# Gated attention with a 4-bit FFN: weights decoded as two exact 16-bit products on GpSimd, and DMA transposes in pairs

## The chip, the cores and the metric

One Trainium2 chip, all eight cores. Each core works on its own half of one batch element's tokens and needs nothing from the others. The metric is the device time of the slowest core, in microseconds.

## The reference

The input is x of 4 x 1024 x 512. An attention block with 16 heads of 32 and a FFN of width 1408 are both applied to the layer-normalised x, and the result is x plus their gated product.

```python
xn = _layernorm(x, axis=-1)
s = _L0_attn_ref(xn, L0_attn_Wqkv, L0_attn_bqkv, L0_attn_Wo, L0_attn_bo)
g = _silu(_L0_ffn_ref(xn, L0_ffn_gate_up_packed, L0_ffn_gate_up_scales, L0_ffn_down_packed, L0_ffn_down_scales))
x = x + s * g
```

The FFN weights are 4-bit codes, eight to an int32, with one float16 scale for each output row and each group of 128 inputs:

```python
vals = _FP4_LUT[nib.astype(jnp.int32)].reshape(out_f, in_p * 8)
s = scales_f16.astype(jnp.float32).T
s_full = jnp.repeat(s, group_size, axis=1)
return vals * s_full
```

The FFN is `silu(gate) * up` through the down projection, then divided by the root mean square of its row. The attention has causal ALiBi scores and a softmax.

## The kernel before

All products run in float16 with both operands split: a high half, and a low half that holds the rest. A product of two split operands is three matmuls (high x high, high x low, low x high).

**The work.** A core has eight tiles of 128 keys and four of 128 queries. A prologue loads and normalises x, turns it on TensorE, and makes the values and the first group of queries and keys. The main loop has 66 steps. Each of the first 64 is one head and one query tile (four steps to a head, 256, 1024, 512 and 768 columns wide). In step s TensorE makes the scores of step s + 2, transposes the probabilities of step s - 1, multiplies those of step s - 2 by the values, and in between runs about two pieces of four matmuls of the FFN or of a later group of queries and keys (`PLAN[s]`). VectorE runs `masked_max(s + 1)` first, then the low halves of the transposed probabilities (L1009), then `read`s of finished items, `head_out`, the weight splits `w_to_lo` (L998) and a half of a `decode`. ScalarE runs the exponentials and the high halves. GpSimd runs the low halves of queries and keys (`qk_to_lo`, L565), the low halves of the hidden layer (`item("up", i)`, L602), and `head_out` (L590, L594). For an up item that ended before step s, VectorE makes the product in its step s, ScalarE the high half in its step s + 1, and GpSimd, in its own step s, waits for that.

**The decoding.** FFN weights come in nine batches (six of gate and up, three of down). VectorE turns the codes of one batch into fp8 numbers in `code_bits` with six operations in two halves of three (`decode(k, 0)` and `decode(k, 1)`, L1032 to L1045); `code_bits` has two places, so batch k waits until every row of batch k - 2 has been made from it. A batch has four rows (the last one three), 35 in all; row d is 128 x 512 weights (rows 20 to 23 are 128 x 256). For each row GpSimd multiplies the codes by the float32 scales into a float32 tile (`dec_scaled`, L577), ScalarE casts it to the high half (`dec_to_hi`, L881), and VectorE subtracts that for the low half (`dec_to_lo`, L1116). Both halves lie side by side in one of four places of `dec_rows`. SyncE then turns them by one DMA transpose into the weights (`turn_weights`).

**The order.** It is written out: rows 0 to 3 are in the prologue; row d of a later batch has a step in `dec_at`: rows 4 to 7 steps 2 to 5, rows 8 to 15 steps 8 to 15, rows 16 to 19 steps 22 to 25, rows 20 to 23 steps 29 to 32, rows 24 to 27 steps 34 to 37, rows 28 to 31 steps 39 to 42, and rows 32 to 34 steps 44 to 46. The product runs on GpSimd at the head of the step before `dec_at`, cast and subtraction in the step itself, and the transpose on SyncE one step later. Decodes are at steps 2 and 4 (batch 2), 6 and 8, 12 and 14, 16 and 18, 28 and 30, 33 and 35, 38 and 40 (batch 8). Their batches are needed by TensorE from step 11 (batch 1), 22, 33, 39, 45 and, for down, 48 on. SyncE's queue also carries the loads of each head's queries and keys (`load_heads`), 12 small transfers of which the first four need the high and low halves of the first items of a group.

## Time and profile before

| | |
|---|---|
| median of 3 runs | 259.15 us (257.85 to 272.6) |
| the profiled execution | 257.43 us, span of its slowest core 255.6 us |
| spans of the eight cores | 253.1 to 255.6 us |
| TensorE busy (modelled) | 239.0 us |
| VectorE busy | 207.5 us |
| ScalarE busy | 166.6 us |
| GpSimd busy | 108.2 us |

The span goes from the first to the last instruction of a core. Busy times of TensorE are modelled, since matmuls are pipelined. In the rows, PE is TensorE, DVE VectorE, ACT ScalarE, POOL GpSimd and SPq SyncE's queue of DMA issues. L577 is line 577 of the kernel; `x3` at the end of a timeline row says that three instructions were merged into it. An "idle before" in brackets is the time that the engine stood still ahead of the row, with what ended it.

### The profile page before, as it was taken

Reading aid. Unit: us, or ns where it says so; the run is one execution under the profiler, and the core shown is the slowest. Engines: PE = TensorE matmul, PEld = TensorE weight load, DVE = VectorE, ACT = ScalarE, POOL = GpSimd, SP = SyncE. Lnnn points to the kernel's source line nnn. Section 1 sums busy time; section 2 is a strip of 40 time slices with the busy share of each in tenths; the row PEclk is TensorE's granted clock in tenths of the full one; section 3 lists DMA queues with packets and bytes.
Section 4 is the critical chain, followed back from the end, with each engine's and each line's share of the span. In section 5 each row is a group of like instructions: output and inputs, shape, how many; then the busy total and the mean of one; then the engine's idle time right before and its main releaser. Section 6 shows DMA issues by size and latency. Waiting matters only on the chain.

```text
span 255.6 us, 5247 instructions; the slowest of 8 cores (253.1 to 255.6 us)
## 1 busy us (share of the span) xinstructions
PE 239.0 (93%) x1813; PEld 138.6 (54%) x1813; DVE 207.5 (81%) x448; ACT 166.6 (65%) x295; POOL 108.2 (42%) x122
## 2 busy tenths in 40 slices
PE   6889999599897988999999999999999999999993
PEld 2344444255563554566575655655666666666541
DVE  4669966658999999978989999999898668777245
ACT  2533565358897677867866896878676578678220
POOL 2016786105537362343540774626540340306683
PEclk9999999889999999999999999999999999999998
DMA  6998334426363636332463313574889320310004
GB/s 173 271 303 227 104 60 98 102 60 94 90 76 83 122 90 128 84 113 64 90 99 71 73 39 75 117 149 105 88 111 186 110 53 13 99 65 4 1 3 164
DMA packets 49803, 25.93 MB, mean 101 GB/s; under 512 B 38128, under 2 KB 44400, under 8 KB 49648
## 3 DMA queue, kind: packets, MB, share of 16 engines
q1 hardware_dynamic: 49776, 25.59, 45.8%
q8 instruction: 15, 0.25, 0.4%
q14 instruction: 12, 0.10, 0.1%
HBM read 9.58 MB, written 1.05 MB: 42 GB/s over the span
## 4 chain that ended last, share of the span: by engine, by line
PE 68%; DVE 16%; issue 6%; DMA 4%; ACT 3%; SPq 1%; DVEq 0%; ACTq 0%
PE work L677 40%; PE pt L669 12%; PE ops L764 5%; DVE pt_sb L1009 4%; PE longs L744 3%; DVE x_region L1116 3%; DMA h_region<-in_wqkv 3%; DVE scores_sb L1058 3%; PE longs L778 2%; PE shorts L744 2%; DMA wgu_sb<-x_region 1%; PE work L778 1%; PE shorts L778 1%; DVE code_bits L1040 1%; ACT tf L859 1%
## 5 line engine op out<-in xcount | busy, mean ns | idle before, releaser
L847 ACT ACTIVATE pt_sb<-pt 128x512 f16<-128x512 f32 (+1 forms) x96 | 46.9, 523 | 32.6 <-PE pt L669 32.2
L677 PE MATMUL work<-xT,wgu_sb 128*128 128x512 f16 x264 | 64.1, 384 | 2.7 <-DMA wgu_sb<-x_region 2.7
L1009 DVE SCALAR_TENSOR_TENSOR pt_sb<-pt,pt_sb 128x512 f16<-128x512 f32 (+1 forms) x96 | 54.6, 596 | 14.4 <-ACT pt_sb L847 14.1
L871 ACT ACTIVATE scores_sb<-scores_sb,mn 128x256 f32<-128x256 f32 (+1 forms) x64 | 53.1, 829 | 11.8 <-DVE mn L1058 11.4
L577 POOL TENSOR_TENSOR x_region<-code_bits,scales_f 128x512 f32<-128x512 fp8e5 (+1 forms) x35 | 36.6, 1052 | 28.5 <-DVE x_region L1116 25.1
L669 PE MATMUL pt<-ident,scores_sb 128*128 128x128 f32 x320 | 46.1, 274 | 0.9 <-DVE pt_sb L1009 0.6
L669 PEld LDWEIGHTS pt<-ident,scores_sb 128*128 128x128 f32 x320 | 37.1, 141 | 12.9 <-issue 5.3
L677 PEld LDWEIGHTS work<-xT,wgu_sb 128*128 128x128 f16 x264 | 24.2, 98 | 26.8 <-DVE vals L1074 3.1
L677 PE MATMUL work<-xT,wqkv_sb 128*128 128x512 f16 x144 | 34.2, 379 | 0.6 <-issue 0.6
L1058 DVE CUSTOM_DVE_ANT_0 scores_sb<-longs,dist 128x1024 f32<-128x1024 f32 (+1 forms) x32 | 34.6, 1082 | 0.0
L677 PE MATMUL work<-wqkv_sb,h_region 128*128 128x512 f16 x132 | 31.4, 379 | 0.0
L602 POOL TENSOR_TENSOR h_region<-th,h_region 128x512 f16<-128x512 f32 x11 | 13.0, 1183 | 43.2 <-ACT h_region L913 43.2
L764 PEld LDWEIGHTS ops<-vals,pt_sb 128*128 128x128 f16 x640 | 27.9, 97 | 4.6
L764 PE MATMUL ops<-vals,pt_sb 128*128 128x66 f16 x640 | 29.8, 193 | 0.0
L1116 DVE TENSOR_TENSOR x_region<-x_region 128x512 f16<-128x512 f32 (+1 forms) x35 | 27.6, 790 | 1.9 <-ACT x_region L881 1.9
L565 POOL TENSOR_TENSOR qk_nat<-tf,qk_nat 128x512 f16<-128x512 f32 x12 | 14.8, 1231 | 16.8 <-ACT qk_nat L866 16.8
L881 ACT CAST x_region<-x_region 128x512 f16<-128x512 f32 (+1 forms) x35 | 20.8, 594 | 0.9 <-POOL x_region L577 0.8
L677 PEld LDWEIGHTS work<-xT,wqkv_sb 128*128 128x128 f16 x144 | 13.3, 98 | 14.3 <-issue 0.8
L677 PE MATMUL work<-wqkv_sb,xT 128*128 128x512 f16 x84 | 18.9, 379 | 1.1 <-DVE xT L1007 1.1
L1058 DVE CUSTOM_DVE_ANT_0 scores_sb<-shorts,dist 128x256 f32<-128x256 f32 (+1 forms) x32 | 17.6, 548 | 2.9 <-PE shorts L744 2.9
L677 PEld LDWEIGHTS work<-wqkv_sb,h_region 128*128 128x128 f16 x132 | 12.0, 98 | 11.6
L744 PE MATMUL longs<-k,q 128*128 128x512 f16 x64 | 17.7, 359 | 0.3 <-DVE mn L1058 0.2
(79 smaller groups left out, 274.6 us busy)
## 6 DMA issues: line engine op xcount, KB each, us to landing
k<-qk_nat SPq DMA_DIRECT2D x64, 64.0 KB, 2.0
h_region<-in_wqkv SPq DMA_DIRECT2D x12, 256.0 KB, 8.4
q<-qk_nat SPq DMA_DIRECT2D x64, 32.0 KB, 1.8
x_region<-in_x SPq DMA_DIRECT2D x3, 512.0 KB, 9.4
x_region<-in_wo SPq DMA_DIRECT2D x1, 1024.0 KB, 7.4
x_region<-in_x SPq DMA_DIRECT2D x1, 1024.0 KB, 6.8
out<-x_region SPq DMA_DIRECT2D x4, 256.0 KB, 2.1
code_region<-in_gu_packed SPq DMA_DIRECT2D x1, 704.0 KB, 7.9
```

Of the source, the lines that this page charges most:

```text
L565: nc.gpsimd.tensor_tensor(qk_nat[:, buf, 1, cols], tf[:, i % 2, :], qk_nat[:, buf, 0, cols], ALU.subtract).then_inc(qk_lo, 1)
L577: nc.gpsimd.tensor_tensor(staged[:, d % 2, 0:dec_width(d)].rearrange("p (t n) -> p t n", n=P), made, scales, ALU.mult).then_inc(dec_made, 1)
L669: mm = nc.tensor.transpose(pt[u % 2][:, i * P:(i + 1) * P], source(i), ident[:, :])
L677: mm = nc.tensor.matmul(dst, *terms[i], start=(i == 0), stop=(i == n - 1))
L744: mm = nc.tensor.matmul(slots[s % 2][:, c:e], q4[:, h % 2, i * P:(i + 1) * P], k4[:, h % 2, c:e], start=True, stop=True)
L764: mm = nc.tensor.matmul(dst, pt_sb[:, place, c, b * P:(b + 1) * P], vals[:, t, h, :], start=(t == 0 and c == 0), stop=(t == 2 * i + 1 and ...
L847: nc.scalar.activation(dst, src, ACT.Copy, scale=scale).then_inc(unit_hi, 1)
L871: nc.scalar.activation(scores_of[n], scores_of[n], ACT.Exp, bias=mn[:, s % 4:s % 4 + 1], scale=-1.0).then_inc(exp_done, 1)
L881: nc.scalar.copy(dec_rows_of(d, 0), staged[:, d % 2, 0:dec_width(d)]).then_inc(dec_hi, 1)
L1009: nc.vector.scalar_tensor_tensor(out=dst, in0=src, scalar=scale, in1=hi, op0=ALU.mult, op1=ALU.subtract).then_inc(unit_lo, 1)
L1058: nc.vector.tensor_tensor_reduce(scores_of[n], slots[s % 2][:, 0:WIDTH[n]], dist[:, S - WIDTH[n]:S], -SLOPES[s // QT] / QK_SCALE ** 2, 3e3 ...
L1116: nc.vector.tensor_tensor(dec_rows_of(d, 1), staged[:, d % 2, 0:dec_width(d)], dec_rows_of(d, 0), ALU.subtract).then_inc(dec_lo[1], 1)
```

## The change

The scale of each group is cut to a short float16 (its last two bits cleared by a mask on VectorE, `cut_scales`), and what was cleared is kept as a second scale. A code times the short scale, and a code times the rest, both fit into float16 exactly. So both halves of a row are two products of the same codes, and no cast and no subtraction are needed: GpSimd makes both in one `tensor_tensor` over 128 x 2 x 4 x 128 elements with float16 output. Rows 1 and 3 of the prologue are made by ScalarE, in eight activations of 128 columns each with the scale as a per-partition operand. The staging tile goes.

The product moves from the head of step `dec_at` - 1 to the end of step `dec_at` on GpSimd, behind that step's items and `head_out`. It waits for the codes, for the scales and, from row 4 on, for the transpose of the pair that used its place.

SyncE turns two neighbouring rows with one DMA transpose (four for two rows where the batch is narrow), once both are made; the last row goes alone. In the prologue the transposes of rows 0 to 3 all come before the first load of heads. The order of the prologue changes in PROLOGUE, and on GpSimd the three low halves of the first queries and keys come after rows 0 and 2.

```diff
-                ("qk", 0), ("x", 6), ("x", 7), ("dec", 0), ("v", 4), ("dec", 1), ("qk", 1), ("dec", 2), ("qk", 2),
-                ("v", 5), ("dec", 3), ("v", 6), ("v", 7)]
+                ("qk", 0), ("x", 6), ("x", 7), ("dec", 0), ("dec", 1), ("v", 4), ("dec", 2), ("dec", 3), ("qk", 1),
+                ("qk", 2), ("v", 5), ("v", 6), ("v", 7)]
...
-    LO_BY_DVE = [True for d in range(DECS)]
+    MAKER = ['act' if d in (1, 3) else 'pool' for d in range(DECS)]
...
+        def dec_free(engine, d):
+
+            engine.wait_ge(codes, batch_of[d] + 1)
+            engine.wait_ge(scales_done, 1)
+            if d >= ROWS:
+                engine.wait_ge(dec_turned[d // 2 % (ROWS // 2)], turned_count(d - ROWS))
+            else:
+                engine.wait_ge(unit_full, unit["x", 3] + 1)
...
-                sp.wait_ge(*lo_made(d))
+                if not turned_at(d):
+                    return
+                low = d - d % 2
+                for e in range(low, d + 1):
+                    sp.wait_ge(*made(e))
...
-                sp.dma_start_transpose(turned.rearrange("p c (t f) -> p (c t) f", f=P),
-                                       dec_rows[d % ROWS].rearrange("p c n -> p (c n)")
-                                       ).then_inc(dec_turned[d % ROWS], 16)
-
-            turn_weights(0)
-            turn_weights(1)
+                a, e = low - first_dec[k], g + 1
+                turned = wgu_sb[:, k % RING, a:e, :, :] if kind == "gu" else wdn_sb[:, first + a:first + e, :, :]
+                sp.dma_start_transpose(turned.rearrange("p g c (t f) -> p (g c t) f", f=P),
+                                       row_region[:, low % ROWS * 1024:(low % ROWS + e - a) * 1024]
+                                       ).then_inc(turned_in, 16)
+
+            for d in range(first_dec[1]):
+                turn_weights(d)
             load_heads(0)
-            turn_weights(2)
-            turn_weights(3)
             load_heads(1)
...
+            def make_dec(d):
+                dec_free(pool, d)
+                no = dec_width(d) // P
+                nc.gpsimd.tensor_tensor(
+                    dec_rows[d % ROWS][:, :, 0:dec_width(d)].rearrange("p c (t n) -> p c t n", n=P),
+                    dec_codes(d).unsqueeze(1).broadcast_to([P, 2, no, P]),
+                    dec_scales(d).unsqueeze(3).broadcast_to([P, 2, no, P]), ALU.mult).then_inc(dec_made["pool"], 1)
...
-            nc.gpsimd.tensor_scalar(scales_f32[:, :], scales_in[:, :], DEC_SCALE, None, ALU.mult).then_inc(scales_done, 1)
-            dec_scaled(0)
-            dec_scaled(1)
-            qk_to_lo(0)
-            dec_scaled(2)
-            qk_to_lo(1)
-            dec_scaled(3)
-            qk_to_lo(2)
+            pool.wait_ge(scales_short, 1)
+            nc.gpsimd.tensor_scalar(scales_f32[:, 0, :], scales_cut[:, :], DEC_SCALE, None,
+                                    ALU.mult).then_inc(scales_short, 1)
+            nc.gpsimd.tensor_tensor(scales_f32[:, 1, :], scales_in[:, :], scales_cut[:, :],
+                                    ALU.subtract).then_inc(scales_short, 1)
+            pool.wait_ge(scales_short, 3)
+            nc.gpsimd.tensor_scalar(scales_f32[:, 1, :], scales_f32[:, 1, :], DEC_SCALE, None,
+                                    ALU.mult).then_inc(scales_done, 1)
+            for d in range(first_dec[1]):
+                if MAKER[d] == "pool":
+                    make_dec(d)
+            for i in range(3):
+                qk_to_lo(i)
...
-                if s - 1 in dec_at and not LO_BY_DVE[dec_at[s - 1]]:
-                    dec_to_lo(dec_at[s - 1])
-                if s + 1 in dec_at:
-                    dec_scaled(dec_at[s + 1])
                 for kind, i in ENDED[s]:
                     item(kind, i)
...
+                if s in dec_at and MAKER[dec_at[s]] == "pool":
+                    make_dec(dec_at[s])
...
+            def make_dec(d):
+                dec_free(act, d)
+                for c in range(2):
+                    for n in range(dec_width(d) // P):
+                        mm = nc.scalar.activation(dec_rows_of(d, c)[:, n * P:(n + 1) * P], dec_codes(d)[:, n, :],
+                                                  ACT.Copy, scale=dec_scales(d)[:, c, n:n + 1])
+                mm.then_inc(dec_made["act"], 1)
...
                 if k >= 2:
-                    dve.wait_ge(dec_made, first_dec[k - 1])
+                    for maker in sorted(set(MAKER)):
+                        if maker in MAKER[:first_dec[k - 1]]:
+                            dve.wait_ge(dec_made[maker], MAKER[:first_dec[k - 1]].count(maker))
...
-                if s in dec_at and LO_BY_DVE[dec_at[s]]:
-                    dec_to_lo(dec_at[s])
```

The calls of `dec_to_hi` on ScalarE and of `dec_to_lo` in VectorE's prologue go as well, and `cut_scales()` is called in that prologue ahead of `decode(0, 0)`.

## Rows read from the trace of the kernel before

**Rows 1.** The page: busy us of each engine, share of span, instructions.

```profile
PE 239.0 (93%) x1813; PEld 138.6 (54%) x1813; DVE 207.5 (81%) x448; ACT 166.6 (65%) x295; POOL 108.2 (42%) x122
```

**Rows 2.** Table of stretches: busy us (instructions) by engine, clock, DMA share, GB/s.

```profile
...
50.00:60.00 10.00, 10.00 (x67) 5.72 (x66) 6.15 (x15) 5.83 (x11) 0.69 (x1) 0.87 0.27 67
80.00:90.00 10.00, 9.80 (x82) 5.91 (x82) 10.00 (x21) 7.77 (x14) 5.16 (x7) 1.00 0.65 122
...
```

**Rows 3.** Timeline (start, us, engine, line): TensorE, then SyncE, loop start.

```profile
...
48.54 3.02 PE L677 MATMUL work<-xT,wgu_sb 128*128 128x512 f16 x8 [2.68 <-DMA wgu_sb<-x_region]
...
40.47 2.49 SPq L496 DMA_DIRECT2D k<-qk_nat  x4
43.00 3.54 SPq L514 DMA_TRANSPOSE wgu_sb<-x_region  x2
...
```

**Rows 4.** Chain that ended last, in order of time: start, us, what.

```profile
...
52.87 1.73 PE work L677 x8
...
```

**Rows 5.** Timeline of VectorE: 128x1024 masked maxima 5, 9, 13, 17, 41, 45.

```profile
...
61.97 1.21 DVE L1058 CUSTOM_DVE_ANT_0 scores_sb<-longs,dist 128x1024 f32<-128x1024 f32 x1
...
72.43 1.22 DVE L1058 CUSTOM_DVE_ANT_0 scores_sb<-longs,dist 128x1024 f32<-128x1024 f32 x1
...
87.68 1.21 DVE L1058 CUSTOM_DVE_ANT_0 scores_sb<-longs,dist 128x1024 f32<-128x1024 f32 x1
...
100.75 1.22 DVE L1058 CUSTOM_DVE_ANT_0 scores_sb<-longs,dist 128x1024 f32<-128x1024 f32 x1
...
168.44 1.22 DVE L1058 CUSTOM_DVE_ANT_0 scores_sb<-longs,dist 128x1024 f32<-128x1024 f32 x1
...
179.51 1.22 DVE L1058 CUSTOM_DVE_ANT_0 scores_sb<-longs,dist 128x1024 f32<-128x1024 f32 x1
...
```

**Rows 6.** Groups by shape: line, engine, operation, tiles, count | busy, mean ns.

```profile
...
L577 POOL TENSOR_TENSOR x_region<-code_bits,scales_f 128x512 f32<-128x512 fp8e5 x31 | 33.9, 1097 | 28.5 <-DVE x_region L1116 25.1 <-DVE code_bits L1045 3.4
...
L1116 DVE TENSOR_TENSOR x_region<-x_region 128x512 f16<-128x512 f32 x31 | 24.8, 800 | 1.4 <-ACT x_region L881 1.4
...
L565 POOL TENSOR_TENSOR qk_nat<-tf,qk_nat 128x512 f16<-128x512 f32 x12 | 14.8, 1231 | 16.8 <-ACT qk_nat L866 16.8
...
L847 ACT ACTIVATE pt_sb<-pt 128x256 f16<-128x256 f32 x32 | 12.2, 380 | 5.6 <-PE pt L669 5.4
...
L577 POOL TENSOR_TENSOR x_region<-code_bits,scales_f 128x256 f32<-128x256 fp8e5 x4 | 2.8, 706 | 0.0
...
```

**Rows 7.** Timeline of all engines, 32 to 36 us: decodes beside GpSimd.

```profile
...
32.66 1.61 POOL L565 TENSOR_TENSOR qk_nat<-tf,qk_nat 128x512 f16<-128x512 f32 x1
...
33.78 0.64 DVE L1032 TENSOR_SCALAR raised<-code_region 128x256 uint32<-128x256 uint32 x1
...
34.23 1.09 POOL L577 TENSOR_TENSOR x_region<-code_bits,scales_f 128x512 f32<-128x512 fp8e5 x1
...
34.34 1.13 DVE L1033 TENSOR_SCALAR code_bits<-code_region 128x256 uint32<-128x256 uint32 x1
...
```

**Rows 8.** Timeline of VectorE: first and last of eight L1116, steps 8 to 15.

```profile
...
77.35 1.65 DVE L1116 TENSOR_TENSOR x_region<-x_region 128x512 f16<-128x512 f32 x1
...
100.15 0.68 DVE L1116 TENSOR_TENSOR x_region<-x_region 128x512 f16<-128x512 f32 x1
...
```

**Rows 9.** Timeline of GpSimd and of VectorE around step 12.

```profile
...
88.58 1.16 POOL L602 TENSOR_TENSOR h_region<-th,h_region 128x512 f16<-128x512 f32 x1 [1.77 <-ACT h_region L913]
89.69 1.05 POOL L577 TENSOR_TENSOR x_region<-code_bits,scales_f 128x512 f32<-128x512 fp8e5 x1
...
89.76 1.13 DVE L1032 TENSOR_SCALAR raised<-code_region 128x256 uint32<-128x256 uint32 x1
90.81 0.28 DVE L1033 TENSOR_SCALAR code_bits<-code_region 128x256 uint32<-128x256 uint32 x1
...
```

**Rows 10.** Timeline of GpSimd and of VectorE around step 38.

```profile
...
161.68 1.16 POOL L602 TENSOR_TENSOR h_region<-th,h_region 128x512 f16<-128x512 f32 x1 [2.21 <-ACT h_region L913]
...
166.09 0.33 DVE L1032 TENSOR_SCALAR raised<-code_region 128x192 uint32<-128x192 uint32 x1
...
```

More of the change, by code:

```diff
@@ L187, in gated_attention_ffn @@
             dec_from[k] = max(dec_from[k], ends["qk", 3 * GROUPS - 1] + 1)
-            assert all(dec_from[k] + g < part_at["y", 0, batches[k][1] + g] for g in range(batches[k][3]))
+            assert all(dec_from[k] + g + 1 < part_at["y", 0, batches[k][1] + g] for g in range(batches[k][3]))
         else:
@@ L191, in gated_attention_ffn @@
                 dec_from[k] = max(dec_from[k], ends["up", 2 * (k - RING) + 1] + 1)
-            assert dec_from[k] + batches[k][3] <= starts["gate", 2 * k], (k, dec_from, starts)
+            assert dec_from[k] + batches[k][3] < starts["gate", 2 * k], (k, dec_from, starts)
     DN_AT = -(-(bits_from[GU_BATCHES - 1] + 11) // QT)
@@ L252, in gated_attention_ffn @@
         x_buf = x_region[:, :].rearrange("p (t d) -> p t d", t=NT)
[L253 to L254 removed]
+        row_region = x_region[:, 0:ROWS * 512].bitcast(F16)
+        dec_rows = [row_region[:, n * 1024:(n + 1) * 1024].rearrange("p (c n) -> p c n", c=2) for n in range(ROWS)]
         gates = x_region[:, 0:QT * D].rearrange("p (t d) -> p t d", t=QT)
@@ L334, in gated_attention_ffn @@
         codes = sem("codes")
+        scales_short = sem("scales_short")
         scales_done = sem("scales_done")
-        dec_made = sem("dec_made")
-        dec_hi = sem("dec_hi")
-        dec_lo = [sem("dec_lo_pool"), sem("dec_lo_dve")]
-        dec_turned = [sem(f"dec_turned{n}") for n in range(ROWS)]
+        dec_made = {"pool": sem("dec_made_pool"), "act": sem("dec_made_act"), "dve": sem("dec_made_dve")}
+        dec_turned = [sem(f"dec_turned{n}") for n in range(ROWS // 2)]
         slot_full = sem("slot_full")
@@ L424, in dec_rows_of, with turned_at, made, dec_codes @@
             return dec_rows[d % ROWS][:, c, 0:dec_width(d)]
-        def lo_made(d):
-            return dec_lo[LO_BY_DVE[d]], sum(LO_BY_DVE[e] == LO_BY_DVE[d] for e in range(d + 1))
+        def turned_at(d):
+            return d % 2 == 1 or d + 1 == DECS
+        def made(d):
+            return dec_made[MAKER[d]], MAKER[:d + 1].count(MAKER[d])
         def turned_count(d):
-            return 16 * sum(1 + (dec_width(e) < 4 * P) for e in range(d % ROWS, d + 1, ROWS))
-        def dec_blocks(d):
+            pairs = [e for e in range(DECS) if e // 2 % (ROWS // 2) == d // 2 % (ROWS // 2) and e // 2 <= d // 2]
+            return 16 * (sum(2 for e in pairs if dec_width(e) < 4 * P)
+                         + len({e // 2 for e in pairs if dec_width(e) == 4 * P}))
+        def dec_codes(d):
             k = batch_of[d]
@@ L961, in _ @@
                     out_to_hi(OUT_STEP[s])
-                if s in dec_at:
-                    dec_to_hi(dec_at[s])
+                if s in dec_at and MAKER[dec_at[s]] == "act":
+                    make_dec(dec_at[s])
                 if s == LAST:
```

64 lines of the change are left out of this document (21 added, 43 removed).

## The prediction

> **What bounds the kernel now.** I read the busy times first: TensorE 239 of 255.6 us, VectorE 207, GpSimd 108 [rows 1]. A busy TensorE here is a modelled one, so the next view is the table of stretches: VectorE is busy for the whole of 80 to 90 us, and the granted clock falls to 0.87 between 50 and 60 [rows 2]. Then the timeline around the start of the main loop: the first gate product starts at 48.54, after 2.68 us in which TensorE stood idle until a weight transpose had landed. Its first eight matmuls take 3.02 us [rows 3], where eight take 1.73 at full clock [rows 4]: that stretch ran at 1.2 GHz, right behind the idleness. Last, where the loop is slow. One head is four steps; I time it from one 128x1024 masked maximum to the next (that of step 4n+1, which VectorE runs in its step 4n). From 168.44 to 179.51 a head with 16 pieces of TensorE's filling takes 11.07 us, the shortest of its kind, which I take as TensorE's pace. Steps 8 to 11 take 15.25 and steps 12 to 15 take 13.07, with the same 16 pieces; steps 4 to 7 10.46 with 15 [rows 5]. So VectorE sets the time in steps 8 to 15: 28.3 us where TensorE needs 22.1. Elsewhere less than 2 us a head is to be had.
>
> **The new product.** It makes 1024 elements a partition in place of 512. Today's takes 1.10 us for 512 and 0.71 for 256 in the mean; the straight line through both gives 1.88 for 1024, and doubling the first gives 2.19. The other GpSimd operation with 16-bit output, L565, takes 1.23 for 512, doubled 2.46 [rows 6]. Bounds 1.88 and 2.46; I take 2.0, as the operands are those of L577. The page GPSIMD Engine Reference of the Trainium skill (§3.1) gives about 2.6 cycles at 1.2 GHz for an element of two inputs, an estimate of 2.22 us for this product; by it each product below is 0.2 us longer and the sum about 1 us higher.
>
> **What goes.** 35 casts on ScalarE and 35 subtractions on VectorE of 0.80 us in the mean [rows 6]. ScalarE's casts lie beside VectorE's work: nothing by themselves. Of the subtractions, those in steps 8 to 15 are on the path: eight, the first at 77.35, the last at 100.15. The first takes 1.65, 1.57 to the start of the next operation, the second 0.81 and six 0.60: 6.0 us. Those in steps 2 to 5 (3.1 us in all) and 16 later full ones lie mostly where TensorE sets the pace.
>
> **What the product does to VectorE.** The four rows of 32.66 to 34.34 are the heart of my sum. A decode operation (L1032) issued at 33.78 ends only after GpSimd's L565 has ended; the next, L1033, issued at 34.34, stretches to 1.13 us and ends just after GpSimd's product of 34.23 to 35.32 [rows 7]. Also the subtraction at 77.35 is stretched to 1.65 us, and in step 12 an L1032 beside a product takes 1.13 where the L1033 behind it takes 0.28 [rows 8, 9]. So operations of VectorE that have both operands or source and result in SBUF take turns with whole GpSimd operations. The subtractions that go are of that kind, but the decodes (two halves a batch, three operations each) and the weight splits L998 stay, and a turn will cost up to 2.0 instead of 1.05. Advanced Engine Details and Errata of the Trainium skill (VectorE Performance Modes) says that the second VectorE port is shared with GpSimd and that each blocks the other; the trace agrees, with 1.13 us for 0.28 of work.
>
> **What the move does.** Before, the product of a row stood one step ahead of its cast and ahead of GpSimd's items. Now it stands last in its step. In step 11 it is behind `item("up", 1)`, which waits for ScalarE's halving in step 12: that item runs at 88.58 [rows 9]. VectorE's decode of batch 4 in step 12 overwrites the codes of rows 8 to 11 and so waits for row 11's product. Written from the start of maximum 9 (72.43 before): with the subtractions gone VectorE comes to this decode at about 15.8 (before 17.3, at 89.76). GpSimd: the lower half of up 1 from 14.9 to 16.1, row 11 to 18.1; then row 12's product is ready at once and takes the next turn, to 20.1. Wait: 4.3 us. In step 14 the decode's three operations wait for the end of row 13 (0.8), for a query's lower half (1.2) and for row 14 (2.0): 4.0. Smaller turns in steps 8 to 10: 1.6 (0.7 a last decode operation, 0.6 and 0.3 two splits). Old turns of 0.85 and 0.8 in the same decodes go. Steps 8 to 15: 28.3 - 6.0 - 1.65 + 9.9 = 30.6, so +2.3.
>
> **The other stretches, by the same working.** Start: ScalarE makes rows 1 and 3 in eight activations each of 128 columns. A 256-column one takes 0.38 [rows 6]; half of it and the whole bound one at 0.19 and 0.38, I take 0.27: 2.2 us a row. Rows 0 to 3 are made by about 37 us, the second double transpose is issued by 39, and a double one that lands even 6 us later (today the last one is in 2.0 us after its issue has ended, 46.54 to 48.54 [rows 3]) is in by 45: the wait of 2.68 us goes. What is late next are the score loads, as the key's lower halves now stand behind two products: some 1.5 us later than the issue ending at 42.96 [rows 3]. First scores 46.6, first gate product 47.5: -1.0, and full clock in the first pieces -1.3. Together -2.3 (bounds 0 and -3.5).
> Steps 2 to 7: -3.1 of subtractions; the second half of batch 2's decode (step 4) comes between rows 5 and 6 and a query's lower half, +3.6; batch 3's decode (step 6) waits for row 7, +0.9: +1.4.
> Steps 16 to 28: no decode meets a full product, TensorE's pace, -0.5.
> Steps 29 to 40: about 1.5 us above TensorE's pace, of which the subtractions give back little, since decodes 7 meet rows 24 and 25: -0.2. Batch 8's decode in step 38 (before at 166.09) waits for row 27, and that is behind the lower half of up 6 (161.68 before [rows 10]): 162.4, row 26 to 164.4, head 8's output to 165.3, row 27 to 167.3, row 28's turn to 169.3. The decode ends 3.3 later than at 166.9; TensorE has about 0.5 us of slack: +2.8, and +0.5 for the second half: +3.1.
> After step 47, no part of the change but the final loads: 0. Pairing the transposes saves SP's issue time only, which lies beside everything else.
> Sum: -2.3 + 1.4 + 2.3 - 0.5 + 3.1 = +4.0 on the profiled execution's own 257.4 us (span 255.6, 1.8 around it): 261.4. The median before is 259.15, with 257.85 as the lowest of three. The likeliest time after, taken between the two starting points, is 261.5, within 1% of before.
>
> **Rivals.** (A) Forecast: VectorE's gain is handed back as turns and as waits for late rows. Its own range is 256 to 266: 256 when VectorE wins both turns after rows 11 and 27 (-4 and a little), 266 with products of 2.46 and one more stretch at 1.2 GHz, since idle stretches of TensorE as long as that before 48.54 are to be expected in steps 14 and 40. Chance 0.47.
> (B) The gain stands: VectorE is let in early and late rows are covered. Then -2.3, -1.0, TensorE's pace in steps 8 to 15 (-5.5), -0.5 and -1.0: 257.4 - 10.3 = 247; with half of the waits, 253. For it: VectorE's total falls from 207 to 180 us, and most batches are needed only ten steps later. Against it: rows 7 and 9. Chance 0.30.
> (C) GpSimd becomes the bound, slower by over 2%. In steps 8 to 15 it has eight products, two halves, a query and two head outputs, 22 us at 2.0 in TensorE's 22.1. It decides from 2.2 us a product: each 0.1 above adds 0.8 us there and about 0.8 in steps 29 to 46; at 2.46 that is 4 us: 265, with repeated low clock 269. Chance 0.18.
> (D) The start gains nothing, as the late score loads or a slow double transpose hold TensorE, while the loop gains a little: 256 to 260. Chance 0.05.
> A measurement of this kernel tells about 2% from no change. Faster by over 2% (below 254): most of B, 0.25. Slower (above 264.3): C, 0.07 of A, 0.01 of D, 0.26. Within: the rest, 0.49. The range for 8 in 10 reaches into B and C: 251 to 267.
>
> **What would show it.** The product at 1.9 to 2.2 us for 128x1024; no idleness over 1.5 us before the first gate product, and no half clock after it; L1032 in step 12 and step 38 stretched by 2 us or waiting on GpSimd's product; a head of steps 8 to 11 near 14 us and of 12 to 15 near 16. If those two heads come to 11.5 each and decodes keep their 0.3 us, B was right. A product above 2.3, with GpSimd over 95% busy in steps 8 to 15, is C. The forecast is most wrong if VectorE does not wait for row 11 and row 27 at all.

## The result and the profile after

The median of five runs each goes from 259.05 us to 262.64 us. One run of each kernel (272.6 and 277.65 us) fell in a slower state, in which the cores of a die show a lower clock, and the ratio leaves these two out. The ratio is 1.016, with a 95% interval of 1.012 to 1.021. That is a small loss: it is clear of no change, but the interval reaches past the 2% within which two times count as the same. The forecast was 261.5 (251 to 267). The profiled execution's slowest core takes 261.4 us, where it took 255.6.

The page of the changed kernel, busy times (compare [rows 1]), and the new product among the groups by shape (busy, mean ns of one, idle before):

```profile
PE 241.0 (92%) x1813; PEld 140.5 (54%) x1813; DVE 193.6 (74%) x414; ACT 153.5 (59%) x276; POOL 130.8 (50%) x122
...
L594 POOL TENSOR_TENSOR x_region<-code_bits,scales_f 128x1024 f16<-128x1024 fp8e5 x29 | 56.5, 1962 | 5.2 <-DMA wgu_sb<-x_region 3.9 <-DVE code_bits L1064 1.2
```

VectorE has lost 13.9 us of work and ScalarE 13.1, GpSimd has gained 22.6, and the kernel is slower. The product takes 1.96 us in the mean (2.0 was taken; a single undisturbed one takes 1.91), and GpSimd is busy for half of the span. What the two engines now wait for is in the view of the waits (total, times, longest):

```profile
PE shorts L761 <- DVE mn L1077: 10.2, 4, 5.1
...
DVE raised L1051 <- POOL x_region L594: 8.2, 4, 4.2
...
POOL x_region L594 <- DMA wgu_sb<-x_region: 3.9, 2, 2.4
```

The second line is a decode that waits for a late row. The third was in no term of the prediction: a product that waits until a transpose has landed and given its place free.

**The start.** Timeline of TensorE and SyncE's queue, to be held against [rows 3]:

```profile
33.57 4.75 SPq L541 DMA_TRANSPOSE wgu_sb<-x_region  x2
...
38.92 2.52 SPq L509 DMA_DIRECT2D q<-qk_nat  x4
41.48 2.50 SPq L516 DMA_DIRECT2D k<-qk_nat  x4
...
45.47 0.28 PE L761 MATMUL shorts<-k,q 128*128 128x256 f16 x1 [0.19 <-DMA k<-qk_nat]
...
46.02 1.89 PE L694 MATMUL work<-xT,wgu_sb 128*128 128x512 f16 x8
```

Both double transposes are issued before the first load of a head. The first gate product starts at 46.02 in place of 48.54, with no idleness ahead of it and at full clock.

**Step 12.** Timeline of GpSimd, VectorE and TensorE (compare [rows 9]). The first product at 85.11 is row 11's, the second row 12's:

```profile
83.99 1.16 POOL L616 TENSOR_TENSOR h_region<-th,h_region 128x512 f16<-128x512 f32 x1 [1.79 <-ACT h_region L929]
...
85.11 3.78 POOL L594 TENSOR_TENSOR x_region<-code_bits,scales_f 128x1024 f16<-128x1024 fp8e5 x2
...
87.15 1.89 DVE L1051 TENSOR_SCALAR raised<-code_region 128x256 uint32<-128x256 uint32 x1 [2.96 <-POOL x_region L594]
88.96 0.28 DVE L1052 TENSOR_SCALAR code_bits<-code_region 128x256 uint32<-128x256 uint32 x1
...
90.45 0.27 PE L761 MATMUL shorts<-k,q 128*128 128x256 f16 x1 [3.20 <-DVE mn L1077]
91.48 3.42 PE L694 MATMUL work<-xT,wqkv_sb 128*128 128x512 f16 x8
```

VectorE waits 2.96 us for row 11 and then stands 1.89 instead of 0.28 us in an operation that ends with row 12's product. TensorE is idle for 3.20 us, and the eight matmuls behind take 3.42 us in place of 1.89: they ran mostly at the lower level, 1.2 GHz, and the granted clock over 90 to 100 us is 0.83. That clock costs nothing here. On cores 0 and 6 TensorE is idle for the same 3.20 us, the clock stays at 1.00 and the eight take 1.89, and yet this head takes 17.05 to 17.09 us on all eight cores: VectorE sets the time.

**Step 38**, the same views on core 2, the slowest (compare [rows 10]):

```profile
149.66 3.20 SPq L509 DMA_DIRECT2D q<-qk_nat  x4
152.90 2.49 SPq L516 DMA_DIRECT2D k<-qk_nat  x4
155.49 5.06 SPq L536 DMA_TRANSPOSE wgu_sb<-x_region  x4
...
163.60 1.91 POOL L594 TENSOR_TENSOR x_region<-code_bits,scales_f 128x1024 f16<-128x1024 fp8e5 x1 [2.37 <-DMA wgu_sb<-x_region]
...
166.36 3.78 POOL L594 TENSOR_TENSOR x_region<-code_bits,scales_f 128x1024 f16<-128x1024 fp8e5 x2
...
168.40 1.85 DVE L1051 TENSOR_SCALAR raised<-code_region 128x192 uint32<-128x192 uint32 x1 [4.17 <-POOL x_region L594]
...
171.21 0.61 PE L761 MATMUL shorts<-k,q 128*128 128x512 f16 x1 [5.09 <-DVE mn L1077]
```

Row 26 (163.60) waits 2.37 us for the place that the four transposes of rows 22 and 23 hold. Those are issued together, in the turn of row 23. Row 22 was made by 145.5 us, but the turn of row 23 comes behind the eight loads of a head (149.66 to 155.39). So row 27 is late, and VectorE's decode of batch 8 waits 4.17 us for it. On core 0 of the same execution row 26 starts at 160.31 without a wait, and the decode waits 1.85 us.

The cores, all within 2.5 us before, now span 255.3 to 261.4. The wait for the place accounts for a part of that: head 37 to 41 takes 12.7 to 12.8 us on six cores, 13.8 on core 7 and 15.1 on core 2. The other part is the clock. Behind an idleness of 2.7 to 2.8 us head 41 to 45 takes 10.8 us on cores 0, 1 and 6, at a clock of 1.00 over 170 to 180 us, and 12.3 to 12.5 us on cores 3, 4 and 5, at 0.86 to 0.91.

**The balance.** Heads in us, from one 128x1024 maximum to the next as in [rows 5], one trace each (a head of step n is maximum n + 1 to n + 5):

| from maximum | before | after, core 2 | after, core 0 | third place, core 0 | third + halves, core 0 | + rows 11, 13 on ScalarE, core 5 |
|---|---|---|---|---|---|---|
| start of maximum 1 | 47.89 | 46.89 | 46.11 | 46.45 | 46.51 | 46.68 |
| 1 to 5 | 14.08 | 8.79 | 8.78 | 8.80 | 9.00 | 8.90 |
| 5 to 9 | 10.46 | 13.29 | 13.29 | 13.04 | 13.16 | 13.16 |
| 9 to 13 | 15.25 | 12.92 | 12.92 | 13.17 | 12.26 | 12.27 |
| 13 to 17 | 13.07 | 17.06 | 17.06 | 16.63 | 13.14 | 11.81 |
| 17 to 29 | 33.07 | 32.85 | 32.85 | 32.85 | 33.93 | 33.93 |
| 29 to 37 | 24.38 | 24.80 | 24.64 | 24.61 | 25.20 | 24.76 |
| 37 to 41 | 10.24 | 15.08 | 12.75 | 10.09 | 10.88 | 10.82 |
| 41 to 45 | 11.07 | 13.62 | 10.81 | 10.80 | 10.97 | 10.80 |

From maximum 45 on the heads are alike in all kernels.

### The profile page after: what moved, and what is told of

The parts are those of the page before. It is cut to its first block, busy times and chain, and to the rows that moved or that the text cites. A ratio compares the mean times of both kernels' runs of the same rounds, so it can differ in the third digit from the quotient of the medians.

```text
span 261.4 us, 5160 instructions; the slowest of 8 cores (255.3 to 261.4 us)
## 1 busy us (share of the span) xinstructions
PE 241.0 (92%) x1813; PEld 140.5 (54%) x1813; DVE 193.6 (74%) x414; ACT 153.5 (59%) x276; POOL 130.8 (50%) x122
## 4 chain that ended last, share of the span: by engine, by line
PE 67%; DVE 7%; POOL 7%; issue 6%; DMA 5%; SPq 4%; ACT 2%; POOLq 0%; DVEq 0%; ACTq 0%
PE work L694 38%; PE pt L686 12%; PE ops L781 5%; POOL x_region L594 5%; PE longs L761 3%; DMA wgu_sb<-x_region 3%; SPq L536 2%; PE longs L795 2%; PE shorts L761 2%; DMA x_region<-in_x 2%; DVE raised L1051 1%; DVE code_bits L1059 1%; PE longs L812 1%; PE work L795 1%; PE shorts L795 1%
## 5 line engine op out<-in xcount | busy, mean ns | idle before, releaser
L594 POOL TENSOR_TENSOR x_region<-code_bits,scales_f 128x1024 f16<-128x1024 fp8e5 (+1 forms) x33 | 60.8, 1856 | 5.2 <-DMA wgu_sb<-x_region 3.9
L686 PEld LDWEIGHTS pt<-ident,scores_sb 128*128 128x128 f32 x320 | 37.9, 142 | 11.2 <-issue 3.1
L694 PE MATMUL work<-xT,wqkv_sb 128*128 128x512 f16 x144 | 35.8, 392 | 0.6 <-issue 0.6
L616 POOL TENSOR_TENSOR h_region<-th,h_region 128x512 f16<-128x512 f32 x11 | 12.9, 1173 | 43.1 <-ACT h_region L929 43.1
L588 POOL TENSOR_TENSOR qk_nat<-tf,qk_nat 128x512 f16<-128x512 f32 x12 | 14.2, 1184 | 20.7 <-ACT qk_nat L883 20.6
L761 PE MATMUL shorts<-k,q 128*128 128x256 f16 (+1 forms) x32 | 10.7, 334 | 10.4 <-DVE mn L1077 10.2
L604 POOL TENSOR_TENSOR xo<-ored,rsum 128x128 f32<-128x128 f32 x16 | 7.4, 462 | 23.3 <-DVE ored L1086 23.3
```

What stands on the lines that cost most here:

```text
L588: nc.gpsimd.tensor_tensor(qk_nat[:, buf, 1, cols], tf[:, i % 2, :], qk_nat[:, buf, 0, cols], ALU.subtract).then_inc(qk_lo, 1)
L594: nc.gpsimd.tensor_tensor(dec_rows[d % ROWS][:, :, 0:dec_width(d)].rearrange("p c (t n) -> p c t n", n=P), dec_codes(d).unsqueeze(1).broad ...
L616: nc.gpsimd.tensor_tensor(hT[i][:, 1, :], th[:, i % 2, :], hT[i][:, 0, :], ALU.subtract).then_inc(h_lo, 1)
L686: mm = nc.tensor.transpose(pt[u % 2][:, i * P:(i + 1) * P], source(i), ident[:, :])
L694: mm = nc.tensor.matmul(dst, *terms[i], start=(i == 0), stop=(i == n - 1))
L761: mm = nc.tensor.matmul(slots[s % 2][:, c:e], q4[:, h % 2, i * P:(i + 1) * P], k4[:, h % 2, c:e], start=True, stop=True)
```

## The experiments

All ratios are to the kernel before, with 95% intervals. The changed kernel itself stands at 1.016.

**1. The order on SyncE put back.**

```diff
-            for d in range(first_dec[1]):
-                turn_weights(d)
+            turn_weights(0)
+            turn_weights(1)
             load_heads(0)
+            turn_weights(2)
+            turn_weights(3)
             load_heads(1)
```

> The changed kernel with one thing put back: SyncE issues the transpose of rows 2 and 3 behind the first loads of heads, as before the change. The prediction's start term (2.3 us) was worked out from the transposes of the prologue coming ahead of those loads. Theory: the second pair lands later, the first gate product comes at 48 to 49 in place of 46.0, 1.5 to 2.5 us of idleness are back in front of it, and its first eight matmuls take 3.0 in place of 1.9 us; the time is 2 to 4 us over the change's (ratio 1.023 to 1.032). Rival (rows 1 and 3 made on ScalarE, and the row products made earlier, give the whole gain, the order on SyncE none): the first gate product stays within 0.5 us of 46.0 and the ratio near 1.016.

Measured: 265.56 us, ratio 1.029 (1.025 to 1.034). Timeline of SyncE's queue and TensorE, core 3:

```profile
33.46 2.27 SPq L541 DMA_TRANSPOSE wgu_sb<-x_region  x1
38.81 2.47 SPq L509 DMA_DIRECT2D q<-qk_nat  x4
41.33 2.43 SPq L516 DMA_DIRECT2D k<-qk_nat  x4
43.86 2.02 SPq L541 DMA_TRANSPOSE wgu_sb<-x_region  x1
...
48.41 3.42 PE L696 MATMUL work<-xT,wgu_sb 128*128 128x512 f16 x8 [2.47 <-DMA wgu_sb<-x_region]
```

The second double transpose is issued at 43.86, behind the loads; in the change both are issued by 38.32. The gate product is 2.4 us later (48.41 against 46.02), 2.47 us of idleness are back, and its eight matmuls take 3.42 in place of 1.89 us. That is 3.9 us, and the time is 0.013 of 258 us, 3.3 us, over that of the change. So the gain at the first gate product needs this order of calls: rows made earlier, and rows made on ScalarE, bring nothing there without it (48.41 against 48.54 in the kernel before). That the order is enough by itself is not shown. In the kernel before VectorE makes the low half of row 3 only by 45.29 us, where in the change row 3 is made by 36.30; the new order with the old rows was not run. VectorE before, core 2:

```profile
43.75 1.54 DVE L1116 TENSOR_TENSOR x_region<-x_region 128x512 f16<-128x512 f32 x1
```

**2. Eight subtractions put back on VectorE**, one in each of steps 8 to 15, on data that nobody uses.

```diff
                 if s in OUT_STEP:
                     out_to_lo(OUT_STEP[s])
+                if 8 <= s < 16:
+                    nc.vector.tensor_tensor(x_region[:, 2048 + s % 4 * 256:2304 + s % 4 * 256].bitcast(F16),
+                                            x_region[:, 3072:3584], x_region[:, 3584:4096], ALU.subtract)
```

> The changed kernel with one subtraction of the old kind (two 128x512 float32 operands in SBUF, float16 result) put back on VectorE in each of steps 8 to 15, on a tile that nobody reads. The prediction booked 6.0 us for taking these eight away. Theory: each costs 0.6 us where VectorE is busy, more where it meets a product of 1.96 us; heads 9 to 13 and 13 to 17 together grow from 30.0 by 4 to 8 us, ratio 1.031 to 1.047. Rival (VectorE waits for late rows anyway in steps 12 and 14, so the subtractions hide in these waits): less than 3 us, ratio below 1.028.

Measured: 271.16 us, ratio 1.051 (1.047 to 1.054). The two heads of steps 8 to 15 take 16.70 and 19.50 us (core 5) where the change takes 12.92 and 17.06: 6.2 us more. The prediction booked 6.0 us for taking these eight away. Part of the 6.2 is longer turns, since the products they meet now are longer (the eight are busy for 8.3 us). The gain was real, then, and the turns and waits of the change are laid over it. In the whole the eight cost 9 us, and the ratio is above the 1.031 to 1.047 that were expected, since heads 17 to 21 and 37 to 41 grow as well; that part I did not take apart. One of the eight, and one that met products:

```profile
93.00 0.69 DVE L1212 TENSOR_TENSOR x_region<-x_region 128x512 f16<-128x512 f32 x1
...
100.36 2.02 DVE L1064 TENSOR_SCALAR code_bits<-code_bits 128x512 uint32<-128x512 uint32 x1
102.30 2.39 DVE L1212 TENSOR_TENSOR x_region<-x_region 128x512 f16<-128x512 f32 x1
```

**3. The product at the head of its step**, ahead of the items and the head's output.

```diff
             for s in range(LAST + 1):
+                if s in dec_at and MAKER[dec_at[s]] == "pool":
+                    make_dec(dec_at[s])
                 for kind, i in ENDED[s]:
                     item(kind, i)
...
-                if s in dec_at and MAKER[dec_at[s]] == "pool":
-                    make_dec(dec_at[s])
```

> The changed kernel with one move: GpSimd's product of a row stands at the head of its step, ahead of that step's items and of the head's output, no longer behind them. Theory (late rows make VectorE's decodes of steps 12 and 38 wait): the waits of VectorE for row 11 (2.96 us) and row 27 (4.17 us) shrink to under 1 us, steps 12 to 15 fall from 17.1 to about 14.5 and steps 36 to 39 from 12.7 (15.1 on the slowest core) to about 11; the time is 0.98 to 1.00 of the kernel before. Rival (length of the turns alone costs the time): the stretched decode operations of 1.9 to 2.0 us stay and the time stays within 1 us of the changed kernel, ratio 1.01 to 1.02.

Measured: 259.39 us, ratio 1.007 (1.005 to 1.010). In step 12 VectorE no longer waits for row 11. Timeline of core 6:

```profile
83.41 1.19 DVE L1051 TENSOR_SCALAR raised<-code_region 128x256 uint32<-128x256 uint32 x1
84.41 3.88 POOL L594 TENSOR_TENSOR x_region<-code_bits,scales_f 128x1024 f16<-128x1024 fp8e5 x2
84.52 2.00 DVE L1052 TENSOR_SCALAR code_bits<-code_region 128x256 uint32<-128x256 uint32 x1
86.55 2.02 DVE L1059 SCALAR_TENSOR_TENSOR code_bits<-raised,code_bits 128x256 uint32<-128x256 uint32 x1
```

But its three operations now take 1.19, 2.00 and 2.02 us, one turn each: with an up item's lower half and with the two products. Head 13 to 17 stays at 16.95 us, where about 14.5 was expected. The wait was taking up what turns would cost, and goes over into turns when it is removed. The wait for row 27 was expected to fall under 1 us as well and does not: VectorE still waits 1.5 to 4.0 us, since one product, now at the head of its step, stands 5.1 to 7.6 us before a place that a transpose holds. Most of what is gained is in heads 29 to 37: 23.4 us, in the change 24.4 to 24.9.

**4. A third place for codes**, so that a decode waits for the rows of batch k - 3 in place of k - 2.

```diff
+        code_place = [code_bits[:, 0, :, :, :], code_bits[:, 1, :, :, :],
+                      x_region[:, 3072:4096].bitcast(U32).rearrange("p (a q w) -> p a q w", q=4, w=16)]
...
-                if k >= 2:
+                if k >= 3:
                     for maker in sorted(set(MAKER)):
-                        if maker in MAKER[:first_dec[k - 1]]:
-                            dve.wait_ge(dec_made[maker], MAKER[:first_dec[k - 1]].count(maker))
+                        if maker in MAKER[:first_dec[k - 2]]:
+                            dve.wait_ge(dec_made[maker], MAKER[:first_dec[k - 2]].count(maker))
```

The place is `code_place[k % 3]` wherever codes are written or read.

> The changed kernel with a third place for the codes, in the part of the x tile that the dropped staging tile leaves free, so that a decode waits for the rows of the batch before the last but one; the order of the work stays. Theory of the late rows: the idle time of VectorE ahead of L1051 (8.2 us in all) falls to nothing, and with it the idle stretches of TensorE of 5 us before the score products, so 4 to 5 us less than the changed kernel, ratio to before 0.99 to 1.00. The turns of up to 2 us stay. Rival (turns or the ring of row places are the cause): ratio 1.01 to 1.02 as the changed kernel.

Measured: 255.89 us, ratio 0.995 (0.992 to 0.998). All waits of VectorE for a product are gone; head 13 to 17 is hardly better (16.63), as in experiment 3. Nearly all of the gain is in step 38: head 37 to 41 takes 9.4 to 10.3 us on seven cores, and 12.54 on core 7. There the decode falls beside two products, on core 0 (span 252.8, against 256.5) into a gap between them. Core 7, then core 0:

```profile
162.91 0.25 DVE L1053 TENSOR_SCALAR raised<-code_region 128x192 uint32<-128x192 uint32 x1
162.91 3.90 POOL L596 TENSOR_TENSOR x_region<-code_bits,scales_f 128x1024 f16<-128x1024 fp8e5 x2
163.08 1.97 DVE L1054 TENSOR_SCALAR x_region<-code_region 128x192 uint32<-128x192 uint32 x1
165.08 1.95 DVE L1061 SCALAR_TENSOR_TENSOR x_region<-raised,x_region 128x192 uint32<-128x192 uint32 x1
```

```profile
161.73 1.92 POOL L596 TENSOR_TENSOR x_region<-code_bits,scales_f 128x1024 f16<-128x1024 fp8e5 x1 [1.54 <-DMA wgu_sb<-x_region]
163.10 0.67 DVE L1053 TENSOR_SCALAR raised<-code_region 128x192 uint32<-128x192 uint32 x1
163.69 0.45 DVE L1054 TENSOR_SCALAR x_region<-code_region 128x192 uint32<-128x192 uint32 x1
164.17 0.59 DVE L1061 SCALAR_TENSOR_TENSOR x_region<-raised,x_region 128x192 uint32<-128x192 uint32 x1
164.51 3.90 POOL L596 TENSOR_TENSOR x_region<-code_bits,scales_f 128x1024 f16<-128x1024 fp8e5 x2
```

Core 0 is better off because its row 26 waited 1.54 us for a transpose: the next products start 1.6 us later, behind the decode. A later GpSimd makes VectorE faster by 2.4 us here: the three operations span 4.1 us on core 7 and 1.7 us on core 0. Core 7 also has head 41 to 45 at 12.46 us in place of 10.80, at a granted clock of 0.71 over 166 to 170 us.

**5. The product in two operations** of 512 elements, high and low half.

```diff
-                nc.gpsimd.tensor_tensor(
-                    dec_rows[d % ROWS][:, :, 0:dec_width(d)].rearrange("p c (t n) -> p c t n", n=P),
-                    dec_codes(d).unsqueeze(1).broadcast_to([P, 2, no, P]),
-                    dec_scales(d).unsqueeze(3).broadcast_to([P, 2, no, P]), ALU.mult).then_inc(dec_made["pool"], 1)
+                for c in range(2):
+                    nc.gpsimd.tensor_tensor(
+                        dec_rows_of(d, c).rearrange("p (t n) -> p t n", n=P), dec_codes(d),
+                        dec_scales(d)[:, c, :].unsqueeze(2).broadcast_to([P, no, P]),
+                        ALU.mult).then_inc(dec_made["pool"], 1)
```

Whoever waits for a row of GpSimd's counts two operations in place of one.

> The changed kernel with the product of a row made in two GpSimd operations of 512 elements, high half then low half, in the same place. Theory of the turns: a decode operation beside a product is stretched to at most about 1.1 us in place of 2.0, VectorE gains some 4 to 6 us over the loop, of which 1 to 3 us reach the time: ratio to before 1.00 to 1.01; the waits for rows 11 and 27 stay or grow by the second operation's start (0.1 us each). Rival (only late rows matter): no change against the changed kernel, or slightly slower.

Measured: 262.39 us, ratio 1.019 (1.014 to 1.023): no gain, where 1.00 to 1.01 was expected. The group shows 1.09 us an operation, 2.18 for a row:

```profile
L595 POOL TENSOR_TENSOR x_region<-code_bits,scales_f 128x512 f16<-128x512 fp8e5 x58 | 61.5, 1089 | 4.2 <-DMA wgu_sb<-x_region 2.9 <-DVE code_bits L1065 1.2
...
DVE raised L1052 <- POOL x_region L595: 8.9, 4, 4.2
```

Turns are shorter, but the waits for late rows (8.9 us) are not, since a row is no sooner ready. Head 13 to 17 does gain (15.4 to 16.5 us), but head 37 to 41 loses (13.3 to 16.1, in the change 12.7 to 15.1): a product there waits up to 3.1 us for a place. Why that wait grew I did not take apart.

**6. Every row turned by itself**, its place given free singly.

```diff
         def turned_at(d):
 
-            return d % 2 == 1 or d + 1 == DECS
+            return True
...
-                low = d - d % 2
+                low = d
-                turned_in = dec_turned[d // 2 % (ROWS // 2)]
+                turned_in = dec_turned[d % ROWS]
```

The counts that TensorE and the makers of rows wait for follow.

> The changed kernel with every row turned by a DMA transpose of its own, as before, with four semaphores for four places; products as changed. Theory (pairing is off the path except that it holds row places longer): GpSimd's idle time for a landed transpose (3.9 us on the slowest core, 1.2 on others) falls to under 1 us, the slowest core comes down to the others (about 257 to 258 us of span), ratio 1.00 to 1.01. Rival (pairing saves time): SyncE's queue is fuller, loads of heads come later and the ratio is above 1.02.

Measured: 258.87 us, ratio 1.005 (1.002 to 1.007), spans 254.6 to 257.1. No product waits for a transpose any more, and the waits of VectorE for rows are 5.8 to 6.0 us on every core, where the change has 8.2 on core 2, 7.0 on core 7 and 5.8 to 5.9 on the rest. Head 29 to 37 takes 23.4 us on every core, in the change 24.4 to 24.9, and head 37 to 41 12.7 to 12.9. Row 26 starts right behind the item ahead of it (core 4):

```profile
159.19 1.17 POOL L614 TENSOR_TENSOR h_region<-th,h_region 128x512 f16<-128x512 f32 x1 [4.47 <-ACT h_region L927]
160.31 1.92 POOL L592 TENSOR_TENSOR x_region<-code_bits,scales_f 128x1024 f16<-128x1024 fp8e5 x1
...
DVE raised L1049 <- POOL x_region L592: 5.9, 4, 3.0
```

So the pairing, which the prediction had cost at nothing, costs 0.011 of the time, 3 us, in the kernel as it was changed. The low clock of head 41 to 45 is still there on five cores (12.4 to 12.5 us).

**7. Third place and single transposes.**

> The third place for codes, and every row turned by a transpose of its own with its place freed singly. Theory: the two losses are different ones. The third place alone gave 0.995, single transposes alone 1.005 where the change has 1.016, so each takes away about 1 to 2%; if they add, the ratio is 0.983 to 0.99, the heads 37 to 41 and 41 to 45 come to about 12.5 and 11, no GpSimd product waits for a DMA for more than 0.5 us, and no core is over 2 us longer than the others. Rival (both take away the same idleness of steps 36 to 40): no better than the third place alone, 0.993 to 0.997.

Measured: 258.57 us, ratio 1.003 (1.002 to 1.005): worse than the third place alone, against both expectations. Core 4, step 38:

```profile
163.27 3.79 POOL L594 TENSOR_TENSOR x_region<-code_bits,scales_f 128x1024 f16<-128x1024 fp8e5 x2
...
163.45 1.85 DVE L1051 TENSOR_SCALAR raised<-code_region 128x192 uint32<-128x192 uint32 x1
165.22 1.96 DVE L1052 TENSOR_SCALAR x_region<-code_region 128x192 uint32<-128x192 uint32 x1
```

With no place to wait for, the products are early on every core and the decode falls beside two of them, as on core 7 of experiment 4: head 37 to 41 takes 12.5 us on all eight. Two fixes that each gain do not add, because one takes away the gap by which the other had gained.

**8. Third place and two operations; and all three.** What should survive any phase is a shorter turn.

> The third place for codes and the product in two operations of 512 elements a partition, together. Theory: waits for late rows and turns with whole GpSimd products stand in for each other at steps 12 and 38. With the wait gone, shorter products should now pay: the three turns of 1.2 + 2.0 + 2.0 us in the decode of step 12 become three of about 1.0 to 1.2, head 13 to 17 falls from 16.6 to 14 to 15 us, and the ratio to the kernel before from 0.995 to 0.985 to 0.99. Rival (GpSimd's load is the bound, the order of its turns does not matter): two operations of half the length carry a second fixed part, GpSimd is busier by 0.1 us a row, and the ratio is 0.995 to 1.0.

> All three: third place, single transposes, the product in two operations. Theory: the turns in steps 12 and 38 are near 1.0 to 1.2 us each and nothing waits for a late row or for a row's place; ratio 0.975 to 0.985. Rival (GpSimd's load bounds steps 8 to 15 and 34 to 46): not below the better of the two pairs.

Measured: 253.83 us, ratio 0.983 (0.981 to 0.985), and 253.59 us, ratio 0.982 (0.980 to 0.984). The two can't be told apart. Step 12 of the first, core 2:

```profile
84.03 1.20 DVE L1054 TENSOR_SCALAR raised<-code_region 128x256 uint32<-128x256 uint32 x1
85.15 1.13 DVE L1055 TENSOR_SCALAR code_bits<-code_region 128x256 uint32<-128x256 uint32 x1
86.32 1.15 DVE L1062 SCALAR_TENSOR_TENSOR code_bits<-raised,code_bits 128x256 uint32<-128x256 uint32 x1
```

Three turns of 1.2 us in place of 1.2, 2.0 and 2.0; head 13 to 17 falls from 16.63 to 13.14 us. The same two operations that gave nothing in experiment 5 are worth 0.011 here. Single transposes on top shorten head 29 to 37 by 1.0 to 1.6 us (to 23.8) and lengthen head 37 to 41 on most cores (11.7 us, without them 10.3 to 11.7). GpSimd works 5.5 us longer than in the change (136.3 us busy), and it does not matter. Against this, head 17 to 21 takes 11.18 us in place of 10.09, as the decode of step 16 now meets the later half products. The granted clock of the first is 0.997 or above on every core; TensorE's longest wait for a maximum is 1.7 us.

**9. Rows made on ScalarE**: 11 and 27 in the change; 11, 13 and 27 on top of experiment 8; and 11 and 13 only.

```diff
-    MAKER = ['act' if d in (1, 3) else 'pool' for d in range(DECS)]
+    MAKER = ['act' if d in (1, 3, 11, 27) else 'pool' for d in range(DECS)]
```

> The changed kernel with rows 11 and 27 (those for which the decodes of steps 12 and 38 wait) made on ScalarE in eight activations of 128 columns, as rows 1 and 3 are. Theory: the two waits are GpSimd's queue, not the product as such. ScalarE takes 2.44 us a row, starts as soon as its step allows, and VectorE finds the row done: the waits of 2.96 and 4.17 us on GpSimd's product go, what is left is one turn with the lower half of an up item (1.2) and one with the next product (2.0). The maxima of step 17 and step 41 come 1.5 to 3 us earlier each; ratio to the kernel before 0.995 to 1.005 in place of 1.016. Rival (ScalarE's 2.44 us in one piece hold up an exponential or a high half that TensorE and VectorE wait for): the gain is given back, ratio 1.01 to 1.02.

> The third place and the product in two operations (0.983 so far), and rows 11, 13 and 27 made on ScalarE. Theory: the turns of 1.1 us that are left in the decodes of steps 12, 14 and 38 are with these rows' products; two of them go in each, head 13 to 17 falls from 13.1 to about 11.5 to 12, and the ratio to 0.970 to 0.980. Rival (with no waits left the loop is set by all three engines, and 2.44 us more on ScalarE in a step cost what the turns did): 0.980 to 0.990.

> Third place, product in two operations, and rows 11 and 13 on ScalarE, but not row 27. With row 27 there as well the ratio was 1.000 in place of 0.983. Theory: row 27 alone did that, as its place comes free late and ScalarE stands before it with its exponentials behind; rows 11 and 13 are a gain of 1.3 us in head 13 to 17 (11.8 in place of 13.1). So the ratio comes to 0.975 to 0.981, and head 37 to 41 back to about 11. Rival (any row made on ScalarE in the loop costs in the end what it gives): 0.985 to 1.0.

Measured: 260.23 us, ratio 1.009 (1.006 to 1.012); 258.09 us, ratio 1.000 (0.997 to 1.003); 252.99 us, ratio 0.981 (0.977 to 0.985). The first two miss their expectations (0.995 to 1.005, and 0.970 to 0.980). Row 11 on ScalarE does what was expected: in the first of the three its decode doesn't wait, and head 13 to 17 falls from 17.06 to 15.24 us. Row 27 is what goes wrong. ScalarE in the second kernel, core 4:

```profile
159.00 2.44 ACT L898 ACTIVATE x_region<-code_bits,scales_f 128x128 f16<-128x128 fp8e5 x8 [3.35 <-DMA wgu_sb<-x_region]
161.35 0.71 ACT L891 ACTIVATE scores_sb<-scores_sb,mn 128x512 f32<-128x512 f32 x1
```

It stands 3.35 us before a place that a transpose still holds, and its exponentials and high halves stand behind it. Without row 27 head 37 to 41 is back at 9.9 to 11.7 us (12.3 to 14.0 with it). The last kernel has the lowest median of all, 4.5 us under the kernel before, but its interval holds the ratios of experiment 8.

## Why the prediction came out

The stretches of the prediction against the trace, in us (core 2 in both; where core 0 of the change differs, it is named):

| stretch | predicted | measured |
|---|---|---|
| up to maximum 5 (start, steps 2 and 3) | -3.8 (start -2.3, half of the 3.1 of subtractions) | -6.3 |
| steps 4 to 7 | +2.9 | +2.8 |
| steps 8 to 15 | +2.3 | +1.7 |
| steps 16 to 27 | -0.5 | -0.2 |
| steps 28 to 39 | +3.1 (0.5 of it in step 40) | +5.3 (core 0: +2.8) |
| steps 40 to 43 | 0 | +2.6 (core 0: -0.3) |
| sum | +4.0 | +5.8 |

**The mechanism was right, and its sizes in steps 12, 14 and 38 close.** Rival A's path holds: VectorE's gain of 6.0 us in steps 8 to 15 exists (6.2 in experiment 2) and is handed back. In step 12 the wait and the turn cost 2.96 + 1.61 = 4.6 us (4.3 forecast); in step 14 the decode's three operations take 4.4 instead of 1.1 us, so 3.2 (4.0 forecast); in step 38 on core 0 1.85 + 1.60 = 3.5 (3.3 forecast). The two heads come to 12.9 and 17.1 us, where near 14 and near 16 were named.

**Step that failed: "Pairing the transposes saves SP's issue time only, which lies beside everything else."** A row's place is part of the transpose: in pairs it comes free later, in step 38 behind the eight loads that stand between the turns of two neighbouring rows, a product waits up to 2.4 us for it, and the next decode waits for that product. The sum had no term for it. Single transposes take it away and are worth 3 us of the time (experiment 6). On core 2 it makes head 37 to 41 2.3 us longer than on core 0, and the next head, behind 5.09 us of idleness, takes 13.62 in place of 10.81 us at a granted clock of 0.66 over 170 to 180 us. A stretch at 1.2 GHz had been named as a possibility of the range, not as a term. Why SyncE's queue is later on core 2 than on core 0 in the first place was not tried.

**Term that was mis-sized: the start, "-2.3 (bounds 0 and -3.5)".** The step-2 maximum comes 3.9 us earlier (48.16, before 52.03), outside the bounds. The term was -1.0 for an earlier first gate product and -1.3 for the full clock, and the first of the two is what failed: the product comes 2.5 us earlier (46.02, before 48.54). First scores came at 45.47, not 46.6; before they came at 45.16, so with the key's lower halves behind two products they are some 0.3 us later, not 1.5.

The clock's part was near. The kernel before shows it by itself, since its cores differ. Core 1, to be held against core 2 in [rows 3]:

```profile
47.34 1.89 PE L677 MATMUL work<-xT,wgu_sb 128*128 128x512 f16 x8 [2.67 <-DMA wgu_sb<-x_region]
```

All eight cores are idle for 2.65 to 2.68 us there. On cores 1, 5, 6 and 7 the eight matmuls behind take 1.89 us, at a granted clock of 1.00; on cores 0, 2, 3 and 4 they take 2.94 to 3.55 us, at 0.50 to 0.64 over 50 to 52 us. Head 1 to 5 takes 12.6 to 12.8 us on the first four and 14.0 to 14.1 on the others: the low clock costs some 1.4 us. The prediction came to its 1.3 by taking a 1.73 of the chain from a 3.02 of the timeline; by timeline rows alone, 3.02 - 1.89, it would have been 1.1. Experiment 1 puts idleness and low clock back together: its head 1 to 5 takes 12.5 to 12.8 us on the five cores with the low clock and 11.1 to 11.3 on the three without.

The other 2.4 us ahead of maximum 5 are the subtractions of rows 4 and 5 (1.8) and a wait of 0.7 us for the cast of row 5, of which the prediction had counted 1.5.

**The number is partly luck.** The two errors have opposite signs, -2.5 and about +4.8, so the total is better than its parts. On core 0, which met neither the wait for a place in step 38 nor a low clock, the change costs next to nothing up to maximum 45 (179.21 us, before 178.76 on the same core and 179.51 on core 2). And the forecast of 261.5 lay only 2.4 us above the median known then, 259.15, though the sum said +4.0.

**Rival B** (the gain stands, 247 to 253) is not what the change does, but experiments 8 and 9 come to its upper edge (253.83, 253.59 and 252.99 us), by taking away the waits of rival A and shortening its turns. **Rival C** (GpSimd is the bound) falls with the product's 1.96 us, with GpSimd busy for 7.1 and 8.0 us of the stretches 80 to 90 and 90 to 100, and with experiment 5: 2.18 us a row cost next to nothing. The page GPSIMD Engine Reference of the Trainium skill (§3.1) leads to an estimate of 2.22 us for the product; 1.96 was measured, and the measurement decides. **Rival D** (the start gains nothing) falls with the gate product at 46.02.

## What to carry to other kernels

When work moves from VectorE to GpSimd in longer operations, look for the VectorE operations that stay and work on SBUF: each may stand for one whole GpSimd operation, so the length of an operation counts, not only its sum. A wait at such a place hides turns; remove the wait and shorten the operations together. In head 13 to 17 each alone gave 0.4 to 1.6 us, both together 3.9, and the ratios are 1.016 for the change, 0.995 and 1.019 for one of the two, 0.983 for both. And whatever joins transfers also joins the release of their buffers: follow the ring of places, and what else stands in the queue between the joined transfers, before costing it at nothing.

## What the runs showed of the hardware that I had not expected

The two engines alternate operation for operation: where VectorE's decode has three operations ready beside GpSimd's queue, each of the three ends with one GpSimd operation (1.19, 2.00, 2.02 in experiment 3; 1.20, 1.13, 1.15 in experiment 8). VectorE did not get two operations in between, even where they need 0.28 us each. In the change, core 2, 17 decode operations begin while a GpSimd operation runs, and 16 of them end with it or later. One that began together with a product took its plain 0.25 us (162.91 in experiment 4, core 7).

For this reason a shift of 1.6 us in GpSimd's queue decides over 2.4 us on VectorE (experiment 4). With a lower clock behind it on one of the two, cores that run the same program differ by 3.7 us in span.

The same idleness is not followed by the same clock. In the kernel before, 2.7 us of it were followed by the low clock on four cores and by full clock on four; in step 12 of the change, 3.2 us by the low clock on six and by full clock on two. Whether the low clock costs time depends on who sets it: 1.4 us at the start, 1.5 to 1.7 us in head 41 to 45, nothing in step 12.

Splitting a GpSimd product in two costs 0.22 us (2.18 against 1.96). ScalarE makes a row in 2.44 us, 0.30 for each activation of 128 columns with a scale per partition, where 0.27 was taken.
